# The first product of an expert unit in one group of matmuls, and a one-tile second product

### What is the reference?

```python
# x: 2 x 1024 x 256; HID = F = 1024; E = 8; TOP_K = 2
h = gelu(einsum('bnd,hd->bnh', x, fc1_w) + fc1_b)
shared = einsum('bnh,sh->bns', h, fc2_w) + fc2_b
expert_x = einsum('bnh,bph->bnp', h, experts_w[indices]) + experts_b[indices][:, None, :]
xt = concatenate([shared, expert_x], -1).reshape(2048, 256)
S = sigmoid(xt @ Wg)
G, I = top_k(S, 2)
h = gelu(einsum('nd,edf->enf', xt, W1) + b1[:, None, :])
y = einsum('enf,efd->end', h, W2) + b2[:, None, :]
combine = zeros((2048, 8)).at[arange(2048)[:, None], I].add(G)
out = x + einsum('ne,end->nd', combine, y)
```

### What does the change do?

In a wide unit the first product of a chunk was six matmuls over columns 256 to 384 and then six over columns 0 to 256. It is now six over all 384 columns, or six over 256 in a narrow unit, each version in its own branch. The second product has a branch for the third tile and one for the second tile, which a unit of at most 128 rows leaves out. The table now holds, for each unit, its number of tiles (1, 2 or 3), and TensorE's sequencer loads the numbers of this unit and of the one before in every unit; the packed number for each expert is gone, and an expert's first unit and number of units are loaded each on its own. A one-tile unit can only be the single unit of an expert with at most 128 rows.

```diff
@@ -615,46 +613,48 @@
 
             def unit_stage1(v, c, w, parity, this_wide):
 
-
-                cols = lambda b, k, lo, hi: xT[:, bass.ds(parity, 1), b, k, lo:hi]
+                cols = lambda b, k, n_rows: xT[:, bass.ds(parity, 1), b, k, 0:n_rows]
                 if c == 0:
                     pe.wait_ge(xlo_done, v + 1)
                 pe.wait_ge(gelu_done, C * v + c - 1)
-                with pe.If(this_wide > 0):
+
+                def product(n_rows):
                     n = 0
                     for k in range(KD):
                         for a, b in SPLITS:
-                            nc.tensor.matmul(hps[:, c % 2, UNIT:WIDE], w[:, a, k, c * P:(c + 1) * P],
-                                             cols(b, k, UNIT, WIDE), start=(n == 0), stop=(n == 3 * KD - 1))
+                            mm = nc.tensor.matmul(hps[:, c % 2, 0:n_rows], w[:, a, k, c * P:(c + 1) * P],
+                                                  cols(b, k, n_rows), start=(n == 0), stop=(n == 3 * KD - 1))
                             n += 1
+                    mm.then_inc(s1_done, 1)
+
+                with pe.If(this_wide > 0):
+                    product(WIDE)
                 with pe.Else():
-                    pe.nop()
-                n = 0
-                for k in range(KD):
-                    for a, b in SPLITS:
-                        mm = nc.tensor.matmul(hps[:, c % 2, 0:UNIT], w[:, a, k, c * P:(c + 1) * P],
-                                              cols(b, k, 0, UNIT), start=(n == 0), stop=(n == 3 * KD - 1))
-                        n += 1
-                mm.then_inc(s1_done, 1)
-
-            def unit_stage2(v, c, w, before_wide):
+                    product(UNIT)
+
+            def unit_stage2(v, c, w, tiles_before):
 
                 pe.wait_ge(hsplit_done, C * v + c + 1)
                 if c == 0:
                     pe.wait_ge(y_evac, v)
-                with pe.If(before_wide > 0):
-                    for n, (a, b) in enumerate(SPLITS):
-                        nc.tensor.matmul(yps[:, J, 0:D], hT[:, a, c, J * P:JW * P], w(b, c),
-                                         start=(c == 0 and n == 0), stop=(c == C - 1 and n == 2))
-                with pe.Else():
-                    pe.nop()
-                for j in range(J):
+
+                def product(j):
                     for n, (a, b) in enumerate(SPLITS):
                         mm = nc.tensor.matmul(yps[:, j, 0:D], hT[:, a, c, j * P:(j + 1) * P], w(b, c),
                                               start=(c == 0 and n == 0), stop=(c == C - 1 and n == 2))
-                mm.then_inc(s2_done, 1)
-
-            def expert_body(i, e, w, own, w2_slot, this_wide, before_wide):
+                    return mm
+
+                with pe.If(tiles_before > 2):
+                    product(2)
+                with pe.Else():
+                    pe.nop()
+                with pe.If(tiles_before > 1):
+                    product(1)
+                with pe.Else():
+                    pe.nop()
+                product(0).then_inc(s2_done, 1)
+
+            def expert_body(i, e, w, own, w2_slot, this_wide, tiles_before):
 
 
                 v = NV + i
@@ -662,25 +662,23 @@
                 pe.wait_ge(w_ready[1], own + e)
                 w2 = lambda h, c: w2s[:, bass.ds(w2_slot, 1), h, c, :]
                 products(lambda c: unit_stage1(v, c, w, v % 2, this_wide),
-                         lambda c: unit_stage2(v - 1, c, w2, before_wide),
+                         lambda c: unit_stage2(v - 1, c, w2, tiles_before),
                          lambda c: turn_x(v + 1, JW) if c == 3 else None)
 
-            def unit_kind(i):
-                return pe.value_load(kind_i[0:1, bass.ds(i, 1)], min_val=0, max_val=3)
+            def unit_tiles(i):
+                return pe.value_load(tiles_i[0:1, bass.ds(i, 1)], min_val=0, max_val=JW)
 
             def expert(e, s):
-                plan = pe.value_load(plan_i[0:1, bass.ds(e, 1)], min_val=0, max_val=PLAN[2] * 4 - 1)
-                units, lo = plan % PLAN[0] + 1, plan // PLAN[0] % (PLAN[1] // PLAN[0])
-                wide, wide_before = plan // PLAN[1] % 2, plan // PLAN[2]
-                with pe.Fori(0, units) as u:
-
-                    own, end = (u + (MAXT - 1)) // MAXT, (u + (MAXT + 1) - units) // MAXT
-                    expert_body(lo + u, e, w1s[s], own, own if s else own * -1 + 1,
-                                pe.snap(wide * end), pe.snap(wide_before * (own * -1 + 1)))
+                lo = pe.value_load(first_i[0:1, bass.ds(e, 1)], min_val=0, max_val=MAXU - 1)
+                with pe.Fori(0, pe.value_load(nunits_i[0:1, bass.ds(e, 1)], min_val=1, max_val=MAXT)) as u:
+
+                    i, own = lo + u, (u + (MAXT - 1)) // MAXT
+                    expert_body(i, e, w1s[s], own, own if s else own * -1 + 1,
+                                pe.snap(unit_tiles(i + 1) // JW), unit_tiles(i))
 
             pe.wait_ge(table_ready, 1)
             end0 = pe.value_load(first_i[0:1, 1:2], min_val=1, max_val=MAXU)
-            first_kind = unit_kind(0)
+            first_tiles = unit_tiles(1)
             keep_clock(4)
 
             def first_unit(n_rows):
@@ -694,14 +692,13 @@
                         turn_x(NV + 1, JW)
                 idle_products(2)
 
-            with pe.If(first_kind > 0):
+            with pe.If(first_tiles > 2):
                 first_unit(WIDE)
             with pe.Else():
                 first_unit(UNIT)
             with pe.If(end0 > 1):
                 with pe.Fori(1, end0) as i:
-                    kind = unit_kind(i)
-                    expert_body(i, 0, w1s[0], 1, 0, pe.snap(kind % 2), pe.snap(kind // 2))
+                    expert_body(i, 0, w1s[0], 1, 0, pe.snap(unit_tiles(i + 1) // JW), unit_tiles(i))
             with pe.Else():
                 pe.nop()
             with pe.Fori(1, E - 1, 2) as e:
@@ -723,8 +720,8 @@
                     mm.then_inc(last_done, 1 if j < tiles - 1 else JW - j)
 
             units = unit_count(pe)
-            last_kind = unit_kind(units)
-            with pe.If(last_kind > 1):
+            last_tiles = unit_tiles(units)
+            with pe.If(last_tiles > 2):
                 last_second(units + (NV - 1), JW)
             with pe.Else():
                 last_second(units + (NV - 1), J)
@@ -1063,23 +1060,18 @@
 
             chain(nc.vector.tensor_scalar(thrw[:, :], nunits[:, :], float(UNIT), None, ALU.mult), wait=False)
             chain(nc.vector.tensor_scalar(last[:, :], first[:, 1:E + 1], -1.0, None, ALU.add))
-            chain(nc.vector.tensor_tensor(wide_e[:, :], count[:, :], thrw[:, :], ALU.is_gt), wait=False)
+            chain(nc.vector.tensor_tensor(wide_e[:, :], count[:, :], thrw[:, :], ALU.is_gt))
+            chain(nc.vector.tensor_scalar(thin_e[:, :], count[:, :], float(P), None, ALU.is_le))
+            chain(nc.vector.tensor_tensor(wide_e[:, :], wide_e[:, :], thin_e[:, :], ALU.subtract))
             per_unit = lambda a: a.unsqueeze(1).broadcast_to([P, MAXU + 1, E])
             chain(nc.vector.tensor_tensor(wide_ue[:, :, :], unit_f.unsqueeze(2).broadcast_to([P, MAXU + 1, E]),
                                           per_unit(last[:, :]), ALU.is_equal))
             chain(nc.vector.tensor_tensor(wide_ue[:, :, :], wide_ue[:, :, :], per_unit(wide_e[:, :]), ALU.mult), wait=False)
-            chain(nc.vector.memset(wide[:, 0:1], 0.0))
-            chain(nc.vector.tensor_reduce(wide[:, 1:], wide_ue[:, :, :], AX_X, ALU.add))
-            chain(nc.vector.tensor_scalar(kind[:, :], wide[:, 0:MAXU + 1], 2.0, None, ALU.mult))
-            chain(nc.vector.tensor_tensor(kind[:, :], kind[:, :], wide[:, 1:], ALU.add))
-            chain(nc.vector.tensor_scalar(plan[:, :], first[:, 0:E], float(PLAN[0]), -1.0, ALU.mult, ALU.add))
-            chain(nc.vector.tensor_tensor(plan[:, :], plan[:, :], nunits[:, :], ALU.add))
-            chain(nc.vector.scalar_tensor_tensor(plan[:, :], wide_e[:, :], float(PLAN[1]), plan[:, :],
-                                                 ALU.mult, ALU.add))
-            chain(nc.vector.scalar_tensor_tensor(plan[:, 1:E], wide_e[:, 0:E - 1], float(PLAN[2]), plan[:, 1:E],
-                                                 ALU.mult, ALU.add))
-            chain(nc.vector.tensor_copy(plan_i[:, :], plan[:, :]), wait=False)
-            chain(nc.vector.tensor_copy(kind_i[:, 0:MAXU + 1], kind[:, :]), wait=False)
+            chain(nc.vector.memset(tiles[:, 0:1], 0.0))
+            chain(nc.vector.tensor_reduce(tiles[:, 1:], wide_ue[:, :, :], AX_X, ALU.add))
+            chain(nc.vector.tensor_scalar(tiles[:, 1:], tiles[:, 1:], float(J), None, ALU.add))
+            chain(nc.vector.tensor_copy(tiles_i[:, 0:1 + MAXU + 1], tiles[:, :]), wait=False)
+            chain(nc.vector.tensor_copy(nunits_i[:, :], nunits[:, :]), wait=False)
             chain(nc.vector.tensor_copy(uexp_i[:, :], uexp[:, :]), wait=False)
```

(5 more changed lines are left out.)

### Where does the old version spend its time?

The page is one execution under the profiler, slowest core; times in us unless marked ns, Lnnn a source line. Parts: engine busy times, 40 slices in busy tenths (PEclk is TensorE's granted clock), DMA queues, the critical chain, the costliest instruction groups (busy, mean ns, idle before and its releaser), DMA issues.

```text
span 456.1 us, 11202 instructions
## 1 busy us (share of the span) xinstructions
PE 400.6 (88%) x3283; PEld 392.2 (86%) x3284; DVE 260.2 (57%) x549; ACT 228.8 (50%) x453; POOL 183.2 (40%) x116
## 2 busy tenths in 40 slices
PE   7397999999997779999995959998999999999960
PEld 7297999999987769999995859988999999999860
DVE  4065376665866355737579785549755553655420
ACT  4231466656641074554462737766577765454300
POOL 2055013334345123437288964129632211625062
PEclk9955899999998997999998989999899999999995
DMA  6692152512312590372353634262542223413032
GB/s 182 189 361 89 31 202 72 162 49 71 118 60 97 160 250 5 128 141 46 130 141 114 162 95 78 49 149 25 143 77 51 55 51 72 98 36 37 1 40 31
DMA packets 33756, 46.14 MB, mean 101 GB/s; under 512 B 2776, under 2 KB 30112, under 8 KB 33568
## 3 DMA queue, kind: packets, MB, share of 16 engines
q1 hardware_dynamic: 25472, 35.69, 24.9%
q0 software_dynamic: 7584, 9.85, 13.1%
q10 hardware_dynamic: 672, 0.24, 0.4%
HBM read 32.28 MB, written 15.59 MB: 105 GB/s over the span
## 4 chain that ended last, share of the span: by engine, by line
PE 73%; issue 8%; POOL 5%; DMA 4%; SPq 3%; DVE 3%; ACT 2%; DVEq 0%; POOLq 0%; ACTq 0%
PE hps L635 20%; PE yps L653 18%; PE yps L461 11%; PE hps L450 10%; PE hps L627 6%; PE xps L470 3%; PE yps L647 2%; SPq L241 2%; PE rL L516 2%; DMA xu<-in_x 1%; POOL out_rows L398 1%; POOL expert_rows L381 1%; DVE hT L871 1%; POOL w1s L371 1%; DMA expert_rows<-rows,idx 1%
## 5 line engine op out<-in xcount | busy, mean ns | idle before, releaser
L871 DVE TENSOR_TENSOR hT<-g,hT 128x384 fp32r<-128x384 f32 (+1 forms) x200 | 150.1, 767 | 119.6 <-ACT hT L762 108.8
L756 ACT ACTIVATE g<-hps,biasT 128x384 f32<-128x384 f32 (+1 forms) x200 | 109.4, 547 | 92.4 <-PE hps L635 69.9
L635 PE MATMUL hps<-xT,w1s 128*128 x768 | 117.2, 292 | 13.5 <-issue 13.4
L762 ACT ACTIVATE hT<-g 128x384 fp32r<-128x384 f32 (+1 forms) x200 | 98.0, 491 | 59.8 <-PE yps L653 33.8
L398 POOL DMA_INDIRECT out_rows<-ysb,yidx x39 | 75.7, 1941 | 113.1 <-DVE yidx L1102 106.1
L653 PE MATMUL yps<-w2s,hT 128*128 x768 | 114.4, 288 | 5.2 <-DVE rows L1095 4.9
L635 PEld LDWEIGHTS hps<-xT,w1s 128*128 128x128 f32 x768 | 102.8, 196 | 16.0 <-issue 15.7
L653 PEld LDWEIGHTS yps<-w2s,hT 128*128 128x128 f32 x768 | 101.4, 193 | 6.2 <-issue 5.7
L461 PE MATMUL yps<-fc2T,hT 128*128 (+1 forms) x384 | 57.6, 292 | 4.0 <-issue 2.6
L450 PE MATMUL hps<-xT,fc1T 128*128 128x256 f32 x384 | 59.8, 299 | 0.0
L461 PEld LDWEIGHTS yps<-fc2T,hT 128*128 128x128 f32 x384 | 50.4, 190 | 4.8 <-issue 4.8
(11 more groups left out here) (134 smaller groups left out, 296.6 us busy)
## 6 DMA issues: line engine op xcount, KB each, us to landing
raw<-in_L_ffn_W SPq DMA_DIRECT2D x16, 1024.0 KB, 5.4
xu<-expert_rows SPq DMA_DIRECT2D x18, 397.5 KB, 3.3
expert_rows<-fill SPq DMA_DIRECT2D x8, 397.5 KB, 5.2
xu<-in_x SPq DMA_DIRECT2D x8, 256.0 KB, 2.9
raw<-in_L_cond_fc_w SPq DMA_DIRECT2D x3, 512.0 KB, 5.9
b2bc<-in_L_ffn_b SPq DMA_DIRECT2D x1, 1024.0 KB, 13.5
out_rows<-ysb,yidx POOLq DMA_INDIRECT x39
raw<-in_L_cond_fc_w SPq DMA_DIRECT2D x2, 256.0 KB, 3.4
```

What stands on the lines that cost most here:

```text
L635: mm = nc.tensor.matmul(hps[:, c % 2, 0:UNIT], w[:, a, k, c * P:(c + 1) * P], cols(b, k, 0, UNIT), start=(n == 0), stop=(n == 3 * KD - 1))
L756: nc.scalar.activation(g[:, c, 0:n_rows], hps[:, c % 2, 0:n_rows], func, bias=bias).then_inc(gelu_done, 1)
L762: nc.scalar.activation(hT[:, 0, c, 0:n_rows], g[:, c, 0:n_rows], ACT.Copy).then_inc(hhi_done, 1)
L871: nc.vector.tensor_tensor(hT[:, 1, c, 0:n_rows], g[:, c, 0:n_rows], hT[:, 0, c, 0:n_rows].bitcast(F32), ALU.subtract).then_inc(hsplit_done, 1)
```

### What were the times without the change?

| | |
|---|---|
| median of three executions | 458.15 us |
| the profiled execution | 457.76 us |
| its span in the trace | 456.1 us |
| mean granted TensorE clock | 0.934 |
| TensorE matmuls busy | 400.6 us (88%) |
| VectorE, ScalarE, GpSimd busy | 260.2, 228.8, 183.2 us |
| chain that ended last | TensorE 73%, issue 8%, GpSimd 5%, DMA 4% |
| expert units' first product in that chain (L635, L627) | 20% and 6% |
| expert units' second product (L653, L647) | 18% and 2% |

### What was predicted before the run?

TensorE was taken to set the pace in expert units wherever weights are ready. 458 less 15 (wide matmuls), less 1 (one-tile units), plus 6 (loads), plus 1 (weight waits) is 449 us, put at 448; range 438 to 460.

### Faster or slower?

Run time went up by 19.2%.

The kernel takes 543.21 us after the change (four executions, 539.4 to 546.28) against 456.44 us before (453.43 to 460.93): a ratio of 1.192, 95% interval 1.180 to 1.205, some 87 us slower.

What follows compares the result with a forecast made beforehand.

Steps and rivals of the forecast that it cites:

- The extra branches hide behind queued matmuls: In the expert units: the added branches were claimed to cost no time, covered by matmuls already queued; no size given.
- The loads: TensorE's table loads: two per expert instead of one, two more in each of 16 units at about 0.4 us; 6 us.
- The gain: First product of wide chunks: six 384-column matmuls take about 1.0 us instead of 1.37; 40 chunks save about 15 us.
- The two one-tile units: One or two experts, at 226 to 280 us amid weight waits: about 2.8 us saved each, counted as 1 us.
- The strongest way to a slower kernel: Expert units: each of 32 unit loads costs 0.6 us or more behind a drained queue, 19 us together, giving 462 us.

### Why was the prediction wrong?

The prediction was 448 us, faster; the kernel takes 543.21 us instead of 456.44.

**The main cause: TensorE's sequencer, the unit that takes branches, makes addresses and hands matmuls to the engine, became the limit of the expert units.** Before the change it kept ahead of the engine, with some 2 us to spare in a narrow unit. Two empty branches more in each chunk (an eighth of a unit) of the old kernel, with no matmul changed, took it from 452.92 to 490.48 us. The changed kernel has one branch more a chunk, with the jump at its end, and makes addresses anew in every arm, eight register operations of 0.046 us a narrow chunk where there were two. Each such step also costs some 0.07 us between its record and the next. In the middle of narrow units (those of 256 rows) a chunk takes 2.18 us at full clock where it took 1.41, and such a unit 20.3 us where it took 12.4; the sequencer's records in it are 128 with 11.0 us where they were 62 with 6.1, and with 0.07 us each they fill 20.0 us. With the unit's loads taken out and these branches kept, the kernel still took 524.21 us, against 451.29 us for the old kernel beside it.

The Trainium skill's "Perfetto Trace Analysis", section "Sequencer Loop", says that engine instructions are pushed into a queue while control instructions are executed by the sequencer itself. The trace agrees: before the change matmuls go on every 0.12 us through a branch of 0.208 us (at 339.87 us), and after it TensorE stands for 2.50 us while the sequencer makes the next unit's registers.

**"The extra branches hide behind queued matmuls": this is the step that failed.** It was taken from the chain before the change, in which no branch showed. But a chain shows only that the sequencer was fast enough, not by how much. The slack was some 2 us a narrow unit, 12.4 us of TensorE's time over 10.4 of the sequencer's: one empty branch a chunk took 2.1 us more of the sequencer and added 0.9 us, the second added 1.5. The branches and the address operations of the changed form take 8.6 us more. They had no term in the sum, and the address operations, which the old code had outside the arms, weren't considered at all. The second product's new form alone, with its added branch, took the kernel to 494.95 us, 9% over before.

**The loads were sized too small, and with the wrong measure.** The forecast was 6 us. With the loads alone the kernel took 469.87 us, 4.5% or 20 us more. One load is recorded at 0.30 us with some 0.15 us of register operations behind it, two take 1.3 us, and inside an expert the old bodies' lead hid part of that: 12.4 to 13.3 us a unit. Most of the rest falls at the starts of experts, which now have four loads in a row. With branches that leave no lead, TensorE stood 2.5 us at a unit's start inside an expert and some 4 us at an expert's start. After one such 2.5 us its clock was granted at 0.50 for the next 4.2 us, and twelve matmuls took 2.92 us instead of 1.69. That cost next to nothing, as the sequencer set the pace: a unit whose twelve took 2.03 us was as long, 20.3 us against 20.4.

**The gain was foreseen well, but was not to be had.** Six matmuls of 384 columns take 1.06 us instead of 1.38 in two groups, 0.32 us where 0.37 was forecast; 40 chunks make 13 us. With the new first product alone the kernel took 445.64 us against 451.29, not clear of no change, because its narrow units rose from 12.4 to 14.4 us by the address operations. In the whole change only wide chunks with nine matmuls in the second product keep the gain (2.12 us at best instead of 2.45). The two one-tile units are real, 48 matmuls fewer, but a shorter TensorE phase gives little where the sequencer sets the pace. Both were placed in a stretch where TensorE waits for weights (226 to 280 us before the change); the chain after the change shows the second product with three matmuls a chunk for one of them from 176 to 188 us, outside it, so this term was placed wrongly by half, some 3 us at most.

The parts do not add up by the time of a unit: the loads cost 0.9 us a narrow unit, the first product 2.1, the second 2.4 to 3.3, and the whole 7.9. They do by the sequencer's time, counted as records with 0.07 us each: 0.9 for the loads, 3.7 for the first product and 5.0 for the second are 9.6 us, and less the slack of 2.0 us, 7.6. A part alone has the whole slack to hide in; together they have it once.

The strongest way to a slower kernel was named as the loads, at 462 us. The loads alone came to 20 of the 87 us; the branches were not among the ways considered.

### What carries over to other kernels?

Before adding a branch to a loop of matmuls, sum the sequencer's own records for one round (branches, register operations, loads), with the gap behind each, beside the engine's time for it; a chain without gaps doesn't say how much room is left. Here 0.26 us a taken branch times 8 chunks times 16 units is 33 us of the sequencer's time, more than the 13 us that the wider matmuls could save. Duplicating matmuls into both arms of a branch also duplicates their address operations out of reach of reuse, so a short unconditional body beside a small optional one, as the old kernel had it, can do as well as fewer and wider matmuls (451.29 us against 445.64 us with the first product in arms, not told apart).

### What did the runs show that was not expected?

- A data-dependent branch on TensorE's sequencer is recorded at 0.21 us taken and 0.07 us not taken, and the jump at the end of an arm at 0.17 us, each with 0.06 us or more until the next record: skipping three matmuls (0.355 us) costs the sequencer some 0.3 us, and not skipping them 0.36.
- The records understate the sequencer's work by nearly half: the chunk of 2.18 us holds 1.16 us of records. Two taken branches in a row start 0.26 us apart for 0.20 us of record.
- What an empty branch costs shows in large part at the next unit's start and not beside the branch, as the sequencer's lead is used up there.
- 384-column matmuls keep a spacing of 0.176 us, 256-column ones 0.118 us and 128-column ones 0.104 us: a 128-column matmul is only 0.014 us shorter than a 256-column one, which is what made one group of 384 columns look so cheap beside two groups.
